# An expert layer with its first matrix product turned round and its tiles taken in pairs

### What does this kernel compute?

```python
h = jnp.einsum('mh,eoh->emo', t, w1) + b1[:, None, :]      # H = 256, 2I = 512, E = 16
a = jnp.minimum(h[..., ::2], LIMIT)                        # LIMIT = 7
b = jnp.clip(h[..., 1::2], -LIMIT, LIMIT)
act = a * jax.nn.sigmoid(ALPHA * a) * (b + 1.0)            # ALPHA = 1.702
y = jnp.einsum('emi,edi->emd', act, w2) + b2[:, None, :]
delta = jnp.einsum('me,emd->md', G, y)                     # G: gates of the four chosen experts
```

### What does the change do?

Tiles are taken in pairs (72 pairs, a ring of 12 tile buffers in place of 8). In the first layer the weights become stationary, 128 of the output features at a time, and the turned rows of a tile move, 128 columns; the output has features on partitions and rows on columns. The a half and the b half of the features go to banks of their own, each with both tiles of the pair side by side (512 wide). The bias is added by small matmuls, one for each block of 128 by 128, with the bias as stationary operand. The activation needs no transposes: its f16 parts are the stationary operand of the second layer. The elementwise work is arranged anew in 512-wide instructions, the row copy in one 1024-wide one; the bias of the b half has its 1 added beforehand. Adds to HBM stay one for each tile.

```diff
-    RING = 8
+    PAIRS = 6
+    RING = 2 * PAIRS
+    LAST = STEPS // 2
-    FIRST, TURN, SECOND = 1, 3, 4
-    SCALE = SECOND + 1
+    FIRST, SECOND, SCALE = 1, 2, 3
-    WE = PICK + P
+    WE = PICK + 2
...
     # GpSimd, send
-                pool.wait_ge(y_ready, m * RING + c + 1)
-                wait(pool, result_sent[slot], 16 * (m + q + 1))
+                for r in range(2):
+                    pool.wait_ge(y_ready, 2 * q + r + 1)
+                    wait(pool, result_sent[2 * before + r], 16 * (m + back + 1))
...
     # ScalarE
+            def scale_result(m, q, c):
+                for r in range(2):
...
+                    act.activation(y_t[:, c % 2, r * D:(r + 1) * D], bank[6 + c % 2][:, r * D:(r + 1) * D], ACT.Copy,
+                                   scale=tiles[:, 2 * (c % PAIRS) + r, GATE:GATE + 1]).then_inc(y_ready, 1)
+            def high(q, c):
+                act.activation(act_hl[:, c % 2, 0:2 * D], act_t[:, c % 2, :], ACT.Copy,
+                               scale=A_SCALE / H_SCALE ** 2).then_inc(high_ready, 1)
+            def sigmoid(q, c):
+                act.activation(g_t[:, c % 2, :], bank[2 + c % 2][:, :], ACT.Sigmoid,
+                               scale=ALPHA / H_SCALE).then_inc(sig_ready, 1)
+            def rows_out(q, c):
+                copy(utp[:, c % 2, :], bank[c % 2][:, :].bitcast(F16)).then_inc(u_copied, 1)
...
     # TensorE
-                pe.matmul(to, W[0:96, bass.ds(at + PICK, P)].bitcast(BF16), bias_rows[:, 0:O], start=True, stop=False)
-                        last = pe.matmul(to, utp[:, c % 2, (2 * u_part + h) * P:(2 * u_part + h + 1) * P],
-                                         W[:, bass.ds(at + (w_part * W1PART + h * O), O)],
-            def turn_act(s, c):
-                for k in range(4):
-                    last = pe.transpose(to[:, k * P:(k + 1) * P], act_hl[:, c % 2, k * P:(k + 1) * P], ident16[:, :])
+            def first(to, q, c, half):
+                for r in range(2):
+                    at = start_of(2 * c + r)
+                    for f in range(C):
+                        n = 0
+                        pe.matmul(to[:, r * D + f * P:r * D + (f + 1) * P],
+                                  bias_rows[:, half * D + f * P:half * D + (f + 1) * P],
+                                  W[0:96, bass.ds(at + PICK, 1)].bitcast(BF16).to_broadcast([96, P]),
+                                  start=True, stop=False)
+                        for h in range(C):
+                            for u_part, w_part in ((0, 0), (1, 0), (0, 1)):
+                                n += 1
+                                last = pe.matmul(
+                                    to[:, r * D + f * P:r * D + (f + 1) * P],
+                                    W[:, bass.ds(at + (w_part * W1PART + h * O + half * D + f * P), P)],
+                                    utp[:, c % 2, (4 * r + 2 * u_part + h) * P:(4 * r + 2 * u_part + h + 1) * P],
+                                    start=False, stop=(n == 3 * C))
...
+                if live(q - FIRST):
+                    first_a(q - FIRST, c - FIRST)
+                if live(q):
+                    for r in range(2):
+                        pe.load(starts[2 * c + r], step_at[0:1, bass.ds(2 * q + r, 1)])
+                    turn_rows(m, q, c)
+                if live(q - FIRST):
+                    first_b(q - FIRST, c - FIRST)
+                if live(q - SECOND):
+                    second(q - SECOND, c - SECOND)
...
     # VectorE
-                dve.tensor_copy(actT[:, r, :], bank[4 + r][:, :].bitcast(F16)[:, 0:4 * P]).then_inc(act_copied, 1)
+            def clip(q, c):
+                dve.tensor_scalar(b_t[:, c % 2, :], bank[4 + c % 2][:, :], (LIMIT + 1.0) * H_SCALE,
+                                  (1.0 - LIMIT) * H_SCALE, ALU.min, ALU.max).then_inc(clipped, 1)
+            def swish(q, c):
+                dve.scalar_tensor_tensor(out=g_t[:, c % 2, :], in0=bank[2 + c % 2][:, :], scalar=LIMIT * H_SCALE,
+                                         in1=g_t[:, c % 2, :], op0=ALU.min, op1=ALU.mult).then_inc(m_ready, 1)
+            def activate(q, c):
+                dve.scalar_tensor_tensor(out=act_t[:, c % 2, :], in0=g_t[:, c % 2, :], scalar=SWISH_MAX,
+                                         in1=b_t[:, c % 2, :], op0=ALU.min, op1=ALU.mult).then_inc(act_ready, 1)
```

More of the change, by code:

```diff
@@ L23 @@
+import math
 from contextlib import ExitStack
@@ L83, in moe_block @@
     REGION = N + P
-    RING = 8
+    PAIRS = 6
+    RING = 2 * PAIRS
     STEPS = -(-(N * TOP // P + E - 1) // RING) * RING
     ROUNDS = STEPS // RING
-    FIRST, TURN, SECOND = 1, 3, 4
-    SCALE = SECOND + 1
+    LAST = STEPS // 2
+    FIRST, SECOND, SCALE = 1, 2, 3
+    SWISH_MAX = H_SCALE * LIMIT / (1.0 + math.exp(-ALPHA * LIMIT))
     ROW = D + 2
@@ L125, in moe_block @@
         ones = sb("ones", [P, P], BF16)
-        wqs = sb("wqs", [P, C, D])
-        wks = sb("wks", [P, C, D])
+        wqk = sb("wqk", [P, 2, C, D])
+        wqs, wks = wqk[:, 0], wqk[:, 1]
         wvT = sb("wvT", [P, C, D])
@@ L182, in moe_block @@
         pad_base = sb("pad_base", [1, E + 1])
-        AREA = 4 * TB * D + 2 * D
+        AREA = max(4 * TB * D + 2 * D, RING * ROW + 12 * 2 * D)
         area = sb("area", [P, AREA])
@@ L207, in moe_block @@
             area[0:1, 2 * TB * D + STEPS * (E + n):2 * TB * D + STEPS * (E + n + 1)] for n in range(3))
-        tiles, utp, a_t, b_t, sig_t, m_t, act_t, act_hl, actT, y_t = views(
-            [RING * ROW, 2 * D, 2 * D, 2 * D, 2 * D, 2 * D, 2 * D, 2 * D, 2 * D, 4 * D])
+        tiles, utp, g_t, b_t, act_t, act_hl, y_t = views([RING * ROW] + 6 * [4 * D])
         tiles = tiles.rearrange("p (r n) -> p r n", r=RING)
[L211 to L215, removed]
+        utp, act_hl = (v.bitcast(F16).rearrange("p (r n) -> p r n", r=2) for v in (utp, act_hl))
+        g_t, b_t, act_t, y_t = (v.rearrange("p (r n) -> p r n", r=2) for v in (g_t, b_t, act_t, y_t))
         got, part, ffn, scaled_t, fin, gate_rows = views(
@@ L228, in moe_block @@
         b2_f, b2_parts = raw2[:, 0, 0, :], raw2[:, 0, 1, 0:D // 2].bitcast(BF16)
-        picks = W[0:96, :].bitcast(BF16).rearrange("p (e w) -> p e w", e=E)[:, :, PICK:PICK + P]
+        picks = W[0:96, :].bitcast(BF16).rearrange("p (e w) -> p e w", e=E)[:, :, PICK:PICK + 2]
         wv_raw = raw2[:, 0]
@@ L303, in moe_block @@
         u_copied = sem("u_copied")
-        h_done = sem("h_done")
-        a_ready = sem("a_ready")
-        h_used = sem("h_used")
+        ha_done = sem("ha_done")
+        hb_done = sem("hb_done")
+        sig_ready = sem("sig_ready")
         m_ready = sem("m_ready")
-        sig_ready = sem("sig_ready")
+        clipped = sem("clipped")
         act_ready = sem("act_ready")
@@ L311, in moe_block @@
         low_ready = sem("low_ready")
-        act_turned = sem("act_turned")
-        act_copied = sem("act_copied")
         y_done = sem("y_done")
@@ L345, in apart, with live @@
             engine.sem_inc(wait_over, 1)
-        def live(s):
-            return not isinstance(s, int) or 0 <= s < STEPS
+        def live(q):
+            return not isinstance(q, int) or 0 <= q < LAST
         @block.sync
@@ L361, in _ @@
                     for w, to in ((wk, wks), (wq, wqs)):
-                        sp.dma_start(to[:], w.rearrange("(c p) f -> p c f", p=P)).then_inc(attn_w_loaded, 16)
+                        sp.dma_start(to, w.rearrange("(c p) f -> p c f", p=P)).then_inc(attn_w_loaded, 16)
                     for w, to in ((wv, wv_raw), (wo, wo_raw)):
@@ L532, in _ @@
                 pool.affine_select(out=picks, in_=picks, compare_op=ALU.not_equal, fill=1.0, base=-32 * part_no,
-                                   pattern=[[-1, E], [0, P]], channel_multiplier=1).then_inc(pool_first, 1)
+                                   pattern=[[-1, E], [0, 2]], channel_multiplier=1).then_inc(pool_first, 1)
             power(2, 1)
@@ L548, in send @@
             def send(m, c):
-                pool.wait_ge(y_ready, m * RING + c + 1)
-                q, slot = divmod(c - 2, RING)
-                wait(pool, result_sent[slot], 16 * (m + q + 1))
[L554 to L558, removed]
+                q = m * PAIRS + c
+                for r in range(2):
+                    pool.wait_ge(y_ready, 2 * q + r + 1)
+                    back, before = divmod(c - 1, PAIRS)
+                    wait(pool, result_sent[2 * before + r], 16 * (m + back + 1))
+                    apart(pool)
+                    slot = 2 * c + r
+                    pool.indirect_dma_start(
+                        sums[r], bass.IndirectOffsetOnAxis(ap=tiles[:, slot, TOKEN:TOKEN + 1].bitcast(U32), axis=0),
+                        y_t[:, c % 2, r * D:(r + 1) * D], None, bounds_check=last_token, oob_is_err=False,
+                        compute_op=ALU.add).then_inc(result_sent[slot], 16)
             last_token = pool.to_reg(N - 1)
             pool.wait_ge(sums_zeroed, 32)
-            for c in range(RING):
```

(157 more changed lines are left out.)

### Where does the old version spend its time?

The page is one execution under the profiler, slowest core; times in us unless marked ns, Lnnn a source line. Parts: engine busy times, 40 slices in busy tenths (PEclk is TensorE's granted clock), DMA queues, the critical chain, the costliest instruction groups (busy, mean ns, idle before and its releaser), DMA issues.

```text
span 751.9 us, 17130 instructions
## 1 busy us (share of the span) xinstructions
PE 602.0 (80%) x4091; PEld 418.8 (56%) x4092; DVE 560.3 (75%) x1656; ACT 366.6 (49%) x924; POOL 424.8 (56%) x355
## 2 busy tenths in 40 slices
PE   0789597697745004999999999999999999997884
PEld 0678486576644001566666666666666666664553
DVE  6546859869468558788888888888888888888386
ACT  1145364364443010555555555555555555556483
POOL 6101367677675766355555555555555555556574
PEclk9999799698755555899999999999999999999698
DMA  7493432633533443256555655565555656650684
GB/s 246 151 359 103 141 140 86 210 120 105 198 119 121 155 148 91 36 93 101 94 93 91 102 93 95 95 97 95 98 88 94 98 92 98 93 96 15 224 272 176
DMA packets 76332, 94.38 MB, mean 126 GB/s; under 512 B 11472, under 2 KB 61920, under 8 KB 76304
## 3 DMA queue, kind: packets, MB, share of 16 engines
q1 hardware_dynamic: 49424, 60.34, 27.0%
q0 software_dynamic: 26880, 33.72, 25.9%
HBM read 45.49 MB, written 50.61 MB: 128 GB/s over the span
## 4 chain that ended last, share of the span: by engine, by line
PE 62%; DVE 12%; DMA 9%; issue 6%; POOL 5%; ACT 3%; SPq 1%; DVEq 0%; POOLq 0%; ACTq 0%
PE bank L997 24%; PE bank L1018 12%; PE bank L992 5%; PE bank L984 4%; PE bank L878 4%; PE bank L1007 4%; POOL expert_rows L507 3%; PE bank L835 3%; DMA W<-result_sums 2%; DVE W L1265 2%; PE bank L844 2%; DMA result_sums<-area 2%; DMA raw<-in_L_ffn_w 2%; POOL W L576 2%; PE bank L899 1%
## 5 line engine op out<-in xcount | busy, mean ns | idle before, releaser
L555 POOL DMA_INDIRECT result_sums<-area x144 | 222.5, 1545 | 177.1 <-ACT area L741 148.0
L997 PE MATMUL bank<-W,area 128*128 x864 | 214.3, 385 | 0.0
L753 ACT COPY area<-bank 128x512 f16<-128x512 f16 x144 | 84.3, 585 | 179.6 <-PE bank L984 179.6
L507 POOL DMA_INDIRECT expert_rows<-stage,row_i x128 | 128.5, 1004 | 67.0 <-issue 38.2
L997 PEld LDWEIGHTS bank<-W,area 128*128 128x128 f16 x864 | 84.7, 98 | 76.9 <-issue 3.9
L1018 PE MATMUL bank<-W,area 128*128 x864 | 117.8, 273 | 0.0
L1420 DVE TENSOR_SCALAR area<-bank 128x256 f32<-128x256 f32 x144 | 61.1, 424 | 62.3 <-PE bank L997 62.2
L984 PE MATMUL bank<-ident,area 128*128 128x128 f16 x576 | 56.6, 222 | 47.3 <-DMA area<-expert_rows 47.2
L984 PEld LDWEIGHTS bank<-ident,area 128*128 128x128 f16 x576 | 44.7, 99 | 82.8 <-DMA area<-expert_rows 48.6
L1018 PEld LDWEIGHTS bank<-W,area 128*128 128x128 f16 x864 | 78.3, 98 | 6.9 <-issue 0.2
L1439 DVE SCALAR_TENSOR_TENSOR area<-area 128x256 f32<-128x256 f32 x144 | 61.2, 425 | 15.0
(11 more groups left out here) (170 smaller groups left out, 885.1 us busy)
## 6 DMA issues: line engine op xcount, KB each, us to landing
area<-expert_rows SPq DMA_DIRECT2D x144, 129.0 KB, 2.6
raw<-in_L_ffn_w SPq DMA_DIRECT2D x32, 256.0 KB, 3.2
result_sums<-zero_rows SPq DMA_DIRECT2D x2, 4096.0 KB, 22.2
W<-result_sums SPq DMA_DIRECT2D x32, 256.0 KB, 4.8
X<-in_L_attn_x SPq DMA_DIRECT2D x8, 512.0 KB, 4.7
raw<-in_L_ffn_w SPq DMA_DIRECT2D x32, 128.0 KB, 3.5
out<-W SPq DMA_DIRECT2D x8, 512.0 KB, 3.5
result_sums<-area POOLq DMA_INDIRECT x144, 3.9
```

Source lines behind the costliest of these rows:

```text
L507: pool.indirect_dma_start(rows, bass.IndirectOffsetOnAxis(ap=row_i[:, side, j * TOP + k:j * TOP + k + 1], axis=0), stage[:, j % 2, k, :], ...
L555: pool.indirect_dma_start(sums[c % 2], bass.IndirectOffsetOnAxis(ap=tiles[:, c, TOKEN:TOKEN + 1].bitcast(U32), axis=0), y_t[:, c % 4, :], ...
L753: act.copy(utp[:, c % 2, :], bank[c % 2][:, :].bitcast(F16)[:, 0:4 * P]).then_inc(u_copied, 1)
L997: last = pe.matmul(to, utp[:, c % 2, (2 * u_part + h) * P:(2 * u_part + h + 1) * P], W[:, bass.ds(at + (w_part * W1PART + h * O), O)], sta ...
```

### What were the times without the change?

| what | value |
|---|---|
| runs | 753.65, 753.48, 750.71 us (median 753.48) |
| span of the profiled execution | 751.9 us (its own device time isn't listed beside it) |
| mean granted TensorE clock, whole span | 0.893 |
| TensorE busy: matmuls, weight loads | 602.0 us (80%), 418.8 us (56%) |
| VectorE, ScalarE, GpSimd busy | 560.3, 366.6, 424.8 us |
| from 500 to 600 us: TensorE, VectorE, ScalarE, GpSimd busy | 100.00, 81.25, 58.40, 57.49 us at clock 1.00 |
| indirect DMA adds: on GpSimd, from issue to landing | 1,545 ns and 3.9 us, 144 of them |

### Did it help?

Slower: a run takes 15.3% more time than it did.

The changed kernel took 868.78 us (median of 4 runs, 867.72 to 872.52) against 753.57 us (median of 4, 750.71 to 755.48): a ratio of 1.153 (95% interval 1.148 to 1.157), 115 us slower. The profiled execution took 868.98 us, its span is 866.9 us. By the starts and ends in the records, the time from the first row transposes to the end of the last second layer grew from 399.5 to 518.5 us; what lies before and behind it changed by less than 3 us each. So the whole loss lies in the expert stage.

The account below looks back on a forecast made before the run. TensorE was taken to bound the expert stage: 2.67 us a tile, at best 2.40, about 2.53 with unhidden register instructions, a gain of 20 us over 144 tiles, less 2 or 3 for fill and drain; 734 us, range 712 to 785.

Parts of the forecast that it names:

- the longer fill and drain: Expert stage: working by pairs lengthens its fill and drain, taking 2 or 3 us off the gain.
- TensorE bounds the stage: Expert stage: TensorE has no idle time in a 2.67 us tile; VectorE and ScalarE wait for it.
- 28 matmuls of 128 columns take as long as seven of 512: First layer: 28 short matmuls at 0.055 us take 1.54 us a tile, against 1.53 before: no change.
- Four transposes a tile go: Between the layers: the first layer's output becomes stationary operand, so four activation transposes go, 0.22 us a tile.
- the best case: Expert stage: a tile takes 2.40 us, 0.27 less, which gains 39 us over 144 tiles.
- The second layer falls from 0.70 to 0.64 us: Second layer, per tile: the 585 ns copy of turned rows no longer ends just before its use.
- the first layer's 18 register instructions a tile: TensorE's queue: about 18 for 28 matmuls, 0.83 us a tile, a good part hidden, 0.1 to 0.15 us staying.
- The losing case: TensorE's queue: the 0.83 us are hardly hidden, a tile takes 2.9 us or more, near 785 us; slower 0.30.

### Why was the prediction wrong?

The forecast was a gain of 20 us, 734 us with a range of 712 to 785 (with the 2 or 3 us allowed for the longer fill and drain, its own sum gives 736); the kernel lost 115 us, 868.8 against 753.6. **The main cause is the register work on TensorE's queue: the address computations for the first layer's short matmuls (instructions that work out from a register where the weights stand), helped by two register loads a pair of tiles.** With fixed addresses in the first layer the changed kernel took 725.6 us in place of 868.8, without the loads 807.6, without both 711.7. Leaving out 16 of a pair's 56 first-layer matmuls but none of their address computations left it at 868.4 us; leaving out 16 others together with their address computations brought 720.2.

- *TensorE bounds the stage, and VectorE's and ScalarE's wider instructions are not what the time hangs on.* Right, though in the changed kernel it is TensorE's queue that bounds it and not its matmuls. VectorE's busy time fell by 121 us and the kernel became slower.
- *28 matmuls of 128 columns take as long as seven of 512, 1.54 us a tile.* Right for the matmuls by themselves: with the loads and the first layer's address computations taken away, 28 took 1.57 us. The Trainium skill, page "TensorE: Matmul & The Clock Gate", section "Back-to-back issue gap", gives about 81 ns for each matmul of 128 columns in a sustained stream with weight loads. The changed kernel's 76 ns would seem to bear it out, but the 56 ns without that register work show that the figure of the Trainium skill does not hold for this stream, and that the shape is not what held it up.
- *Four transposes a tile go, and at best a tile takes 2.40 us.* Near, once the loads and the first layer's address computations are gone: 2.46 us (4.91 a pair), and 711.7 us, where the best case was 39 us of gain less 2 or 3, about 717.
- *The second layer falls from 0.70 to 0.64 us, since the copy of the turned rows no longer ends just before its use.* It fell to 0.66 (1.32 a pair), but the copy alone was not the reason. In the kernel before, the copy ended at 502.45 us, the address computation of the next bias matmul, which stands behind the wait for it, started at 502.49 and the matmul at 502.59. Without the loads and the first layer's address computations the kernel before took 743.9 us in place of 753.0, and its second layer took 0.66 us too, although the copy still ended 0.56 us after that layer's start, as before. So the register work was costing it already.
- *Of the first layer's 18 register instructions a tile, 46 ns each or 0.83 us, a good part hides behind transposes and second layer, and 0.1 to 0.15 us stays.* **This is the step that failed: the price of one was too low, and there was nothing left to hide them behind.** The count was right (16 and 2 in a half of a pair, so 18 a tile). But 46 ns is only what the record of one lasts. In the trace of the changed kernel the starts of the first layer's address computations are 124 ns apart at the median, whether one or two matmuls stand between. Eighteen of them take 18 x 124 ns = 2.23 us, more than the 1.54 us of the matmuls that should hide them, and close to the 2.12 us measured for a half. Over a whole pair the queue has 46 such instructions, the second layer's and the loads' included, and two loads that hold it 0.36 us each. By 124 ns that is some 6.4 us by estimate, of 7.05 measured, and more than the 4.8 us a pair of the forecast's best case. So 1.07 us a tile stayed (3.52 against 2.46 without loads and first-layer address computations), not 0.1 to 0.15. The losing case, 2.9 us a tile and 785 us, lay too low for its own figures also: with none of the 0.83 us hidden, the best case's 2.40 becomes 3.23, by estimate some 834 us. The same spacing, 120 to 125 ns, stands in the records of the kernel before.
- *The register loads were not in the sum.* In the kernel before one load a tile, 298 ns, stood behind 1.3 us of long matmuls. Behind the short ones, which the queue can't feed fast enough, two in a row leave TensorE idle for 0.8 to 0.9 us a pair; taking them away saved 61 us.

The two parts overlap: each load costs most when the queue has no lead, and it is the address computations that take the lead away. With fixed addresses and the loads kept, TensorE's waits put down to issue fell from 23.7 to 0.5 us between 400 and 600 us. So 61 and 143 us make 157 together.

Why 46 ns of work come to 124 ns from start to start no run took apart. The Trainium skill, page "Perfetto Trace Analysis", section "Sequencer-only Instruction (DRAIN, etc)", says that of an instruction which only the sequencer handles the profiler records the execution alone, and not its fetch, decode, wait and push. The trace agrees in so far as 78 of the 124 ns lie outside the record; that section of the Trainium skill does not name register instructions. The matmuls between account for little of it: from the address computation of a load to the load itself, with no matmul between, it is still 104 ns.

### What carries over to other kernels?

Before long matmuls are cut into short ones, count what the queue must do for each: instructions that compute an address or load a register are not in the busy time, and once the queue's whole list (some 6.4 us a pair here, by estimate) is longer than the matmuls beside it (4.91), the list sets the time. Price them by the distance from one start to the next, not by the duration of one, and look at the distance between matmul starts: a TensorE that is "busy" can be starved. Two remedies follow from this, though no run here tried them: where addresses come from a register, order or lay out the operands so that one computed address serves more columns, and place register loads where the queue has a lead.

### What was not expected of the hardware?

- A register instruction of 46 ns on TensorE's queue takes 124 ns from its start to that of the next one, with one or two matmuls between. The matmuls in between were free: with 28 of them in a half of the first layer the kernel took 868.8 us, with 20 and the same address computations 868.4.
- A stream of matmuls of 128 columns, each with its own weight load, held 56 ns each over halves of 28 at a granted clock of 1.00, with no address computations among them.
- TensorE's busy share says little of such a loss. Between 400 and 600 us it was 99.4 to 99.5% with the loads alone taken away, at 6.11 us a pair, and 100% with neither loads nor first-layer address computations, at 4.91.
